# Rope tables in f32 instead of bf16, loaded one chunk at a time

## The edit

The two tables become f32, on the host, in DRAM and in SBUF. The SBUF tables hold 1024 tokens instead of 4096. They are loaded at the start of every chunk, once the last rope of the chunk before has read them, and again before the Q stage, and VectorE waits for them there. Every rope reads them from column 0. The other operands of a rope stay bf16.

```diff
@@ rope_tables (host)
-    C = np.vstack([Cc, Cc]).astype(NPBF)
-    Sg = np.vstack([Sc, Sc]).astype(NPBF)
+    C = np.vstack([Cc, Cc]).astype(np.float32)
+    Sg = np.vstack([Sc, Sc]).astype(np.float32)
@@ build_F
-    ctb = nc.dram_tensor("ctb", [128, S], BF16, kind="ExternalInput").ap()
-    stbt = nc.dram_tensor("stbt", [128, S], BF16, kind="ExternalInput").ap()
+    ctb = nc.dram_tensor("ctb", [128, S], F32, kind="ExternalInput").ap()
+    stbt = nc.dram_tensor("stbt", [128, S], F32, kind="ExternalInput").ap()
...
-    t["ctab"] = entt(nc.sbuf_tensor("ctab", [128, S], BF16, side="right"))
+    t["ctab"] = entt(nc.sbuf_tensor("ctab", [128, 1024], F32, side="right"))
...
-    t["stab"] = entt(nc.sbuf_tensor("stab", [128, S], BF16, side="right"))
+    t["stab"] = entt(nc.sbuf_tensor("stab", [128, 1024], F32, side="right"))
...
-    p.inc("sync", "lds", 16, lambda E: E.dma_start(out=t["ctab"][:], in_=ctb))
-    tabv = p.inc("sync", "lds", 16, lambda E: E.dma_start(out=t["stab"][:], in_=stbt))
-    p.wait("dve", "lds", tabv)
...
     for chunk in range(4):
         c0 = chunk * 1024
         xn_dst = t["xn_bf"] if chunk == 0 else t["xnb"]
+        p.wait("sync", "dv", t.get("_tab_dv", 0))
+        p.inc("sync", "lds", 16, lambda E, c0=c0: E.dma_start(
+            out=t["ctab"][:], in_=ctb[:, c0:c0 + 1024]))
+        tabv = p.inc("sync", "lds", 16, lambda E, c0=c0: E.dma_start(
+            out=t["stab"][:], in_=stbt[:, c0:c0 + 1024]))
+        p.wait("dve", "lds", tabv)
         psfree = emit_ln(p, t, xTb[:, c0:c0 + 1024], xn_dst, 1024, 0, ring=lnring)
...
             srcfree, wv_ = emit_rope_sb(p, t, t["kraw"][:, o8 * 1024:(o8 + 1) * 1024],
-                                        t["ctab"], t["stab"], c0, t["kstage"], half * 1024)
+                                        t["ctab"], t["stab"], 0, t["kstage"], half * 1024)
+            t["_tab_dv"] = p.ct["dv"]
...
+    p.wait("sync", "dv", t.get("_tab_dv", 0))
+    p.inc("sync", "lds", 16, lambda E: E.dma_start(out=t["ctab"][:], in_=ctb[:, 0:1024]))
+    tabq = p.inc("sync", "lds", 16, lambda E: E.dma_start(out=t["stab"][:], in_=stbt[:, 0:1024]))
+    p.wait("dve", "lds", tabq)
     qfree = {"pe": p.ct["pe"], "dv": p.ct["dv"], "ac": p.ct["ac"]}
     emit_fmproj(p, t, wq, t["wbufq"], t["xn_bf"], 1024, 0, consume_q, qfree)
```

More of the change, by code:

```diff
@@ L436, in build_A @@
     wv = nc.dram_tensor("wv", [4, 128, 8192], F32, kind="ExternalInput").ap()
-    ct = nc.dram_tensor("ct", [128, TQ], BF16, kind="ExternalInput").ap()
-    stb = nc.dram_tensor("stb", [128, TQ], BF16, kind="ExternalInput").ap()
+    ct = nc.dram_tensor("ct", [128, TQ], F32, kind="ExternalInput").ap()
+    stb = nc.dram_tensor("stb", [128, TQ], F32, kind="ExternalInput").ap()
     kT_out = nc.dram_tensor("kT_out", [E, TQ], BF16, kind="ExternalOutput").ap()
@@ L452, in build_A @@
     t["kstage"] = ent(nc.sbuf_tensor("kstage", [128, 2048], BF16))
-    t["ctab"] = ent(nc.sbuf_tensor("ctab", [128, TQ], BF16))
+    t["ctab"] = ent(nc.sbuf_tensor("ctab", [128, TQ], F32))
     t["qraw_bf"] = ent(nc.sbuf_tensor("qraw_bf", [128, 1024], BF16))
@@ L456, in build_A @@
     t["tmpa_bf"] = ent(nc.sbuf_tensor("tmpa_bf", [128, 1024], BF16))
-    t["stab"] = ent(nc.sbuf_tensor("stab", [128, TQ], BF16))
+    t["stab"] = ent(nc.sbuf_tensor("stab", [128, TQ], F32))
     p = Prog(nc, ent)
@@ L608, in build_B @@
     t["sq_b"] = ent1(nc.sbuf_tensor("sq_b", [128, 1024], BF16, side="right"))
-    t["ctab"] = ent1(nc.sbuf_tensor("ctab", [128, TQ], BF16, side="right"))
+    t["ctab"] = ent1(nc.sbuf_tensor("ctab", [128, TQ], F32, side="right"))
     t["qraw_bf"] = ent1(nc.sbuf_tensor("qraw_bf", [128, 1024], BF16, side="right"))
@@ L612, in build_B @@
     t["tmpa_bf"] = ent1(nc.sbuf_tensor("tmpa_bf", [128, 1024], BF16, side="right"))
-    t["stab"] = ent1(nc.sbuf_tensor("stab", [128, TQ], BF16, side="right"))
+    t["stab"] = ent1(nc.sbuf_tensor("stab", [128, TQ], F32, side="right"))
     t["wbuf"] = ent1(nc.sbuf_tensor("wbuf", [128, 4096], BF16, side="right"))
@@ L1094, in build_F @@
     vstv = []
+    tabv = 0
     for chunk in range(4):
```

## What the kernel has to compute

```python
def _rope_interleaved(x, cos, sin):
    xe, xo = (x[..., 0::2], x[..., 1::2])
    c = cos[None, :, None, :]
    s = sin[None, :, None, :]
    oe = xe * c - xo * s
    oo = xe * s + xo * c
    return jnp.stack([oe, oo], axis=-1).reshape(x.shape)
...
angle = 1.0 / 10000 ** jnp.linspace(0.0, 1.0, HD // 2, dtype=jnp.float32)
freqs = jnp.arange(t, dtype=jnp.float32)[:, None] * angle
cos, sin = (jnp.cos(freqs), jnp.sin(freqs))
q = (x @ Wq.T).reshape(b, t, 2 * H, HD)
k = (x @ Wk.T).reshape(b, t, 2 * H, HD)
v = (x @ Wv.T).reshape(b, t, H, 2 * HD)
q = _rope_interleaved(q, cos, sin)
k = _rope_interleaved(k, cos, sin)
...
attn = o1 - lam * o2            # two softmax attentions per head
...
x = x + attn(xn) + ffn(xn)      # xn = layernorm(x)
```

## Where the time went without the edit

| | before |
|---|---|
| time, median of 3 runs | 5944.53 us (5943.63 to 5944.94) |
| profiled execution, its own time | 5962.91 us |
| span of its slowest core (core 0) | 5961.3 us |
| spans of the 8 cores | 5914.6 to 5961.3 us |
| mean granted TensorE clock, core 0 | 0.820 of full speed |
| PE busy | 4151.7 us, 70% |
| ACT busy | 1922.5 us, 32% |
| DVE busy | 928.0 us, 16% |
| DMA bytes of the core | 309.28 MB |

### Its profile

How to read it: one execution, slowest core, us unless ns; L and a number is a source line. 1 busy time by engine, 2 the same in 40 slices (tenths; PEclk the granted TensorE clock), 3 DMA queues, 4 the chain that set the end, 5 groups by cost and what they waited for, 6 DMA issues and landing times.

```text
span 5961.3 us, 47229 instructions; the slowest of 8 cores (5914.6 to 5961.3 us)
## 1 busy us (share of the span) xinstructions
PE 4151.7 (70%) x16260; PEld 1340.6 (22%) x16260; DVE 928.0 (16%) x1356; ACT 1922.5 (32%) x2155; POOL 163.9 (3%) x306
## 2 busy tenths in 40 slices
PE   3565474556557555577897788887887887788777
PEld 1122121122112211233333333111111111111113
DVE  2222212221221223211111112000000000000002
ACT  2212212221221212100000000665666666666650
POOL 0000000000000000000000000000000000000000
PEclk7787687778767777788898889888888888888888
DMA  3633221312221211132233224000000100000006
GB/s 69 141 104 81 67 98 55 71 69 80 71 69 68 79 46 29 36 56 50 52 69 56 50 48 87 15 15 15 15 15 15 28 15 15 15 15 15 15 12 158
DMA packets 141968, 309.28 MB, mean 52 GB/s; under 512 B 73384, under 2 KB 89768, under 8 KB 124584
## 3 DMA queue, kind: packets, MB, share of 16 engines
q0 software_dynamic: 54336, 220.22, 16.5%
q1 hardware_dynamic: 87400, 86.05, 4.9%
HBM read 367.06 MB, written 58.72 MB: 71 GB/s over the span
## 4 chain that ended last, share of the span: by engine, by line
PE 65%; DVE 12%; ACT 12%; issue 5%; DMA 5%; DVEq 1%; ACTq 1%; SPq 0%; POOLq 0%; POOL 0%
PE ps_b L288 8%; PE ps_a L1140 7%; PE ps_b L1390 6%; PE ps_a L1361 6%; PE ps_d L1401 5%; PE ps_a L1292 5%; PE ps_a L1257 5%; PE ps_b L1395 4%; PE ps_d L1405 4%; PE ps_a L1247 3%; PE ps_b L1247 3%; PE ps_a L366 2%; DVE trow L338 2%; DMA xe<-xTb 2%; ACT e L1383 1%
## 5 line engine op out<-in xcount | busy, mean ns | idle before, releaser
L1383 ACT ACTIVATE e<-ps_a,bias_sb 128x1024 bf16<-128x1024 f32 x1024 | 1142.3, 1116 | 452.9 <-PE ps_a L1366 448.7
L327 PE MATMUL ps_d<-sq_b,mask_bf 128*1 128x512 bf16 x160 | 89.9, 562 | 700.9 <-ACT sq_b L322 571.0
L1361 PE MATMUL ps_a<-q_bf,ktb 64*128 64x512 bf16 x1024 | 415.0, 412 | 112.7 <-DVE xn_bf L1450 98.2
L1390 PE MATMUL ps_b<-e,vtb 128*128 128x512 bf16 x1024 | 403.1, 394 | 59.7 <-ACT e L1383 46.4
L1366 PE MATMUL ps_a<-q_bf,ktb 64*128 64x512 bf16 x1024 | 415.9, 413 | 0.0
L288 PE MATMUL ps_b<-wvbuf,xnb 128*128 128x512 bf16 x1536 | 368.9, 402 | 63.7 <-ACT v_stage L305 63.7
L1395 PE MATMUL ps_b<-e,vtb 128*128 128x512 bf16 x1024 | 404.5, 395 | 0.0
L1405 PE MATMUL ps_d<-e,ones_col_bf 128*1 128x512 bf16 x1024 | 402.4, 393 | 0.0
L1401 PE MATMUL ps_d<-e,ones_col_bf 128*1 128x512 bf16 x1024 | 399.3, 390 | 0.0
L1140 PE MATMUL ps_a<-xnb,wbuf 128*128 128x512 bf16 x1536 | 356.1, 397 | 56.1 <-DVE xnb L224 56.1
L1292 PE MATMUL ps_a<-h_bf,wffn 128*128 128x512 bf16 x1408 | 309.5, 383 | 14.1 <-DMA wffn<-dn 14.1
(11 more groups left out here) (129 smaller groups left out, 3552.2 us busy)
## 6 DMA issues: line engine op xcount, KB each, us to landing
wvbuf<-wv_c POOLq DMA_DIRECT2D x56, 1024.0 KB, 7.9
wffn<-gu POOLq DMA_DIRECT2D x44, 1024.0 KB, 7.9
wbuf<-wk_c POOLq DMA_DIRECT2D x48, 512.0 KB, 5.7
wffn<-dn POOLq DMA_DIRECT2D x32, 704.0 KB, 6.2
xbb<-xTb POOLq DMA_DIRECT2D x32, 512.0 KB, 12.9
kT_s<-kstage SPq DMA_DIRECT2D x64, 256.0 KB, 2.3
v_s<-v_stage SPq DMA_DIRECT2D x32, 512.0 KB, 4.4
ktb<-kT_s SPq DMA_DIRECT2D x16, 1024.0 KB, 5.0
```

The lines of the kernel that those rows point to most:

```text
L1361: p.emit("pe", lambda E, b=b, par=par, koff=koff, qcol=qcol: E.matmul(ps_a[:, par * 1024: par * 1024 + 512], t["ktb"][0:64, koff + b * 128 ...
L1383: ev = p.inc("act", "ac", 1, lambda E, par=par, sl=sl, h=h: E.activation(t["e12"][:, sl * 1024:(sl + 1) * 1024], ps_a[:, par * 1024:(par + ...
L1390: p.emit("pe", lambda E, b=b, sl=sl, koff=koff, first=first, last=last: E.matmul(ps_b[:, 0:512], t["vtb"][:, koff + b * 128: koff + (b + 1 ...
```

## On the chip

The kernel now needs 1.2% more time.

| | before | after |
|---|---|---|
| median of 12 runs each, in turn | 5966.55 us (5933.01 to 6164.36) | 6033.19 us (6014.66 to 6262.30) |
| ratio | | 1.0118, 95% interval 1.008 to 1.0155 |
| spans of the 8 cores, profiled execution | 5914.6 to 5961.3 us, mean 5932.8 | 5989.2 to 6013.1 us, mean 6001.7 |
| end of the Q stage, mean of the 8 cores | 2436.3 us | 2505.9 us |
| DVE busy | 928.0 us | 1013.3 us |

The account below looks back on a forecast made before the run. It took VectorE's rope and head-norm chain, with TensorE waiting in the K/V and Q stages, as the bound. 64 exposed ropes x 1.07 us = 68 us, reloads about 0: 5944.5 + 68 = 6013 us, range 5992 to 6028 us.

Parts of the forecast that it names:

- The pace of the products: In every rope, two products with one f32 operand run at the f32 pace: +534 ns each, +1.07 us per rope.
- The rival that the bf16 pace survives one f32 operand: Rope products stay at 692 ns, time at about 5945 us; chance of within 0.2% 0.09, of faster 0.03.
- Which ropes are exposed: In K/V and Q stages, TensorE waits for three K ropes per wave (48) and 16 Q ropes: 64 x 1.07 us = 68 us.
- The reloads of the tables: Per chunk, loads land while VectorE idles before layer norm; the Q pair lands during the first projection: cost about 0.
- The clock: TensorE's matmuls after each stall already start at the lower clock; 3 us longer stalls leave that, a few us either way.
- the base of the sum: Whole kernel before the change: 5944.5 us, to which the prediction added 68 us.

## Afterwards

### Why the prediction was right in the difference and missed the absolute time

The kernel became slower because VectorE multiplies 1024 elements per partition in 1225 ns instead of 692 ns as soon as one of the two operands is f32, in a place where TensorE waits for it. 64 of the 80 ropes are exposed, that is, TensorE stands still until they are done; each has two such products, 64 x 2 x 0.533 = 68.2 us. TensorE's waits for the square behind a rope grew from 571.0 to 639.1 us, by 68.1 us, and the mean span of the eight cores by 68.9 us. The prediction said just this, +68 us; what missed is the time it added them to.

- **The pace of the products.** The prediction took the pace of a product whose operands are both f32, 1226 ns, for one with a single f32 operand. Measured: 1225 ns in all 160 products. With the cosine table alone turned back to bf16, its product was back at 692 ns, the sine product stayed at 1226 ns, and the added wait was 32.9 us, about half. The rival that the bf16 pace survives one f32 operand is refuted. The Trainium skill, "VectorE: DVE Perf Modes", section "What auto-detection actually checks", says that the packed two-elements-per-cycle mode is taken if every tensor of the instruction is 16-bit, and that an instruction on two tensors reaches no faster mode than that; 692 and 1225 ns agree with it. The section "The TRN2 errata — SBUF-src ops pay a fixed extra latency per instruction" of the same page of the Trainium skill gives (N+151)/0.96 ns for the f32 add of two tensors; for N = 1024 that makes 1224 ns, an estimate by that page, and the products here took 1225 ns.

- **Which ropes are exposed.** A wave is four K projections, their four ropes and two groups of V projections. The prediction left out the first rope of each of the 16 waves, because it runs beside the later K projections, and counted the 48 other K ropes and the 16 Q ropes. With f32 tables only in these 16 first ropes, VectorE was 17 us busier, the wait total did not rise (569.8 us), and the ratio was 0.9997 (0.997 to 1.0024). With f32 tables only in the 16 Q ropes, as many products, the wait rose by 16.6 us and the mean span by 19.4 us. In the changed kernel itself the waits in the K/V stage rose by 51.4 us (48 x 2 x 0.533 = 51.2) and those in the Q stage by 16.7 us. VectorE's busy time grew by 85.3 us in the change as a whole, and 17 of it never reached the end.

- **The reloads of the tables.** The prediction put them at about 0, and the time agrees: with all loads in place and only the first ropes in f32 the ratio was 0.9997. The argument was too generous, though. It read the 35 us of idle time before a row operation of the layer norm as room for the load. That idle stretch opens long before the load can be issued, because the load stands in SyncE's queue behind V stores that wait for the last V copy, and the sine load waits for the cosine table besides. On the slowest core the sine load was issued 6.1 to 6.5 us before the row operation, on another core only 2.8 us before the result that the row operation needs. Where the sine table came last it took 4.0 to 4.9 us from its issue to the start of the row operation, and in three of 24 reloads VectorE did wait for it, by 0.2, 0.5 and 1.9 us. So "about 0" came out with little to spare.

- **The clock.** The prediction allowed a few us either way for longer stalls of TensorE. The matmul behind each of the head-norm's waits took 583 ns in the median before and 585 ns after (376 ns at its fastest, in both), so it starts at the same pace behind the longer stall. The mean end of the Q stage moved by 69.6 us and the products explain 68.2, so nothing of size is left in this pair of traces. An effect of a few us is not excluded: in seven other executions of the kernel before, the mean span of the eight cores lay between 5925.6 and 5945.2 us, and the interval of the ratio, 1.008 to 1.0155, reaches from 48 to 92 us. That the cost is 68 us rests on the waits, not on the time.

- **The absolute time, where it missed.** The prediction gave 6013 us with a range of 5992 to 6028 us; the median of 12 runs is 6033.19 us. The step that failed is the base of the sum, 5944.5 us for the kernel before: over 12 runs in turn with the changed kernel its median was 5966.55 us, 22 us more. The term added to it, 68 us, was right: the two medians of 12 differ by 66.6 us, and 1.0118 times 5944.5 us is 6014.6 us. The base was the median of three runs within 1.3 us of each other, and they are the first three of the 12; the other nine ran from 5933.01 to 6164.36 us. The changed kernel did the same: five of its 12 runs took 6014.66 to 6017.28 us, within 5 us of the forecast, and the other seven 6027.12 to 6262.30 us. The range was cut for the uncertainty of the mechanism and left only 15 us above the forecast, less than the 22 us by which the base was off. What sets how many of the runs of one kernel are long, no experiment here tested.

What stays open: whether longer stalls of TensorE cost or give back a few us through its clock, and what makes one run of the same kernel longer than another.

### What to carry to other kernels

Before the type of one operand of a VectorE product is changed, look for the rows of the same size in both types and take the difference per instruction; then count only the instructions that another engine waits for, by the chain, not by the busy time. A product that another engine does not wait for (here that of the first rope of a wave) takes an f32 operand for nothing. Idle time before an instruction is room for a load only from the moment at which the load can be issued: read that from its queue, and on every core, since the slowest one need not be the one with the least room. Three timings that agree do not give the level of a kernel over 12: a range for an absolute time needs the spread of many timings of the kernel before.

### What the runs showed of the hardware

A single f32 operand costs as much as two: 1225 ns with bf16 x f32 (the rope's products after the change) against 1226 ns with f32 x f32 (`L1275` of the kernel before, whose two inputs are both f32 in the code), and 692 ns with both in bf16; the output is bf16 in all three. The shuffle is no faster in bf16 than the f32 product: 1222 ns for the same 128x1024 bf16 tile, in both kernels.
